# Sorting stage of a graph network: the small steps of the node norm on GpSimd in place of VectorE

### What does this kernel compute?

```python
x = x + gnn(layernorm(x), src, dst, edge_weight, ...)
x = x + ffn(layernorm(x), ...)

def layernorm(x, axis=-1, eps=1e-05):
    m = mean(x); v = var(x)
    return (x - m) / sqrt(v + eps)

def gnn(x, edge_row, edge_col, ...):
    msgs = edge_vals[:, None] * x[edge_col]
    agg = segment_sum(msgs, edge_row)
    h = (1 + eps) * x + agg
    h = bn_relu(h @ W1 + b1); h = bn_relu(h @ W2 + b2)
    return h
```

### What was edited?

The mean, the reciprocal, the shift and the clearing of the input slot leave DVE's program. GpSimd gets a program for all 25 chunks behind its index patterns. The reciprocal is written as a power: `guess` = std to the power `less`, a tile of -1, then one Newton step, guess x (2 - std x guess). Each step waits for the one before it through `Steps`, so there are six instructions a chunk in place of three. The waits on ACT's side are the same: `mean_ready` for the squares, `norm_ready` for the application. In the loop over chunks GpSimd waits before the mean for the shift of the chunk two before, its own, and before the power for the application of the chunk two before, by ACT. Nothing of the norm is tied to the groups of edges any more.

```diff
+                pool.memset(less[:], -1.0).then_inc(less_set, 1)
+                pool.wait_ge(less_set, 1)
+                steps = Steps(pool, pool_steps)
+                def means(i, s):
+                    pool.wait_ge(total_ready, i + 1)
+                    if later(i, 2):
+                        pool.wait_ge(norm_ready, i - 1)
+                        pool.sem_inc(pool_turn, 1)
+                    pool.tensor_scalar(mean[:, s], total_x[:, s], -1.0 / D, None, ALU.mult).then_inc(mean_ready, 1)
+                def scales(i, s):
+                    pool.wait_ge(std_ready, i + 1)
+                    if later(i, 2):
+                        pool.wait_ge(xn_ready, i - 1)
+                        pool.sem_inc(pool_turn, 1)
+                    steps.restart()
+                    steps.link(pool.tensor_tensor(guess[:], std[:, s], less[:], ALU.pow))
+                    steps.link(pool.tensor_tensor(miss[:], std[:, s], guess[:], ALU.mult))
+                    steps.link(pool.tensor_scalar(miss[:], miss[:], -1.0, 2.0, ALU.mult, ALU.add))
+                    steps.link(pool.tensor_tensor(rstd[:, s], guess[:], miss[:], ALU.mult))
+                    pool.tensor_tensor(lift[:, s], mean[:, s], rstd[:, s], ALU.mult).then_inc(norm_ready, 1)
+                def norm(i, s):
+                    means(i, s)
+                    scales(i, s)
+                norm(0, 0)
+                norm(1, 1)
+                with pool.Fori(1, LAST // 2, 1) as i:
+                    norm(2 * i, 0)
+                    norm(2 * i + 1, 1)
+                pool.wait_ge(xn_ready, LAST - 1)
+                pool.memset(xt[:, 0], 0.0).then_inc(slot_set, 1)
+                norm(LAST, 0)
...
-                def means(i, s):
-                    steps.restart()
-                    if i == LAST:
-                        dve.wait_ge(xn_ready, LAST - 1)
-                        dve.memset(xt[:, 0], 0.0).then_inc(slot_set, 1)
-                    dve.wait_ge(total_ready, i + 1)
-                    dve.tensor_scalar(mean[:, s], total_x[:, s], -1.0 / D, None, ALU.mult).then_inc(mean_ready, 1)
-                def scales(i, s):
-                    dve.wait_ge(std_ready, i + 1)
-                    if i >= 2:
-                        dve.wait_ge(xn_ready, i - 1)
-                    steps.link(dve.reciprocal(rstd[:, s], std[:, s]))
-                    dve.tensor_tensor(lift[:, s], mean[:, s], rstd[:, s], ALU.mult).then_inc(norm_ready, 1)
...
-                    i, phase = divmod(n - BATCH, 3)
-                    if 0 <= i < NCH and phase == 0:
-                        means(i, i % 2)
-                    if 0 <= i < NCH and phase == 2:
-                        scales(i, i % 2)
```

More of the change, by code:

```diff
@@ L245, in sort_edges @@
         lift = m.sb("lift", [P, 2, CH, 1])
+        less = m.sb("less", [P, CH, 1])
+        guess = m.sb("guess", [P, CH, 1])
+        miss = m.sb("miss", [P, CH, 1])
         eps_in = m.sb("eps_in", [P, 1])
@@ L310, in sort_edges @@
         norm_ready = m.sem("norm_ready")
+        less_set = m.sem("less_set")
+        pool_steps = m.sem("pool_steps")
         xn_ready = m.sem("xn_ready")
@@ L332, in sort_edges @@
         dve_turn = c.dve_turn
+        pool_turn = c.pool_turn
         COLS = 1 + VALS
```

### Where does the old version spend its time?

The page is one execution under the profiler, slowest core; times in us unless marked ns, Lnnn a source line. Parts: engine busy times, 40 slices in busy tenths (PEclk is TensorE's granted clock), DMA queues, the critical chain, the costliest instruction groups (busy, mean ns, idle before and its releaser), DMA issues. The chain is left out here.

```text
span 3402.4 us, 70209 instructions
## 1 busy us (share of the span) xinstructions
PE 2886.5 (85%) x20200; PEld 2410.0 (71%) x20201; DVE 2419.2 (71%) x5921; ACT 1668.3 (49%) x3267; POOL 747.4 (22%) x733
## 2 busy tenths in 40 slices
PE   4676668888888886999999999977989989679998
PEld 2232337777777776888888888755767767479998
DVE  8887547777777775888888888766565666666665
ACT  3564346666666664222222222675666666543332
POOL 1000005555555554000000000031121121212222
PEclk9998559999999998999999999998999999889999
DMA  2332017777777777999999999101334343466664
GB/s 42 110 112 71 1 37 265 300 277 288 291 291 292 293 292 283 332 334 331 328 340 341 328 340 327 27 0 36 132 138 160 143 155 139 179 216 211 214 211 145
DMA packets 214806, 710.52 MB, mean 209 GB/s; under 512 B 28495, under 2 KB 104313, under 8 KB 189514
## 3 DMA queue, kind: packets, MB, share of 16 engines
q1 hardware_dynamic: 130778, 405.55, 34.6%
q0 software_dynamic: 83952, 304.02, 23.0%
HBM read 383.91 MB, written 340.05 MB: 213 GB/s over the span
## 5 line engine op out<-in xcount | busy, mean ns | idle before, releaser
L1337 PE MATMUL coll_ps_sum<-coll_rows,coll_hot 128*128 128x256 f32 x2940 | 658.6, 381 | 23.9 <-DVE coll_hot L1272 23.3
L988 PE MATMUL send_ps_msg<-send_parts,send_pick 128*128 128x256 f32 x3584 | 555.6, 299 | 110.6 <-ACT send_msg L1028 98.4
L1337 PEld LDWEIGHTS coll_ps_sum<-coll_rows,coll_hot 128*128 128x128 f32 x2940 | 550.6, 191 | 102.4 <-DVE coll_hot L1272 27.5
L988 PEld LDWEIGHTS send_ps_msg<-send_parts,send_pick 128*128 128x128 f32 x3584 | 472.6, 197 | 132.1 <-issue 64.6
L1028 ACT ACTIVATE send_msg<-send_ps_msg 128x1024 f32<-128x1024 f32 x448 | 454.3, 1027 | 215.8 <-PE send_ps_msg L988 190.5
L843 POOL DMA_INDIRECT messages<-send_msg,send_to x448 | 476.7, 1064 | 367.4 <-ACT send_msg L1028 224.0
L891 DVE TENSOR_SCALAR send_pick<-send_ps_local,edges_down 128x512 fp32r<-128x512 f32 x448 | 334.4, 747 | 201.2 <-PE send_ps_local L976 161.1
L1272 DVE TENSOR_SCALAR coll_hot<-coll_nodes,coll_rows 128x128 f32<-128x128 f32 x1470 | 393.6, 341 | 4.7 <-issue 1.9
L1391 ACT ACTIVATE nodes_hid<-coll_ps_turned 128x256 f32 (+1 forms) x98 | 37.6, 384 | 552.3 <-PE coll_ps_turned L1169 552.3
L1934 DVE TENSOR_TENSOR gate_act_lo<-gate_act_h,gate_act_hi 128x512 fp32r<-128x512 f32 x200 | 140.6, 703 | 171.2 <-ACT gate_act_hi L1843 160.6
L2390 PE MATMUL exp_ps_y<-exp_w_hi,exp_hT_hi 128*128 x840 | 244.5, 291 | 6.2 <-DVE exp_hT_lo L2344 6.2
(11 more groups left out here) (322 smaller groups left out, 5858.9 us busy)
## 6 DMA issues: line engine op xcount, KB each, us to landing
coll_rows<-messages SPq DMA_DIRECT2D x98, 1300.0 KB, 7.4
coll_rows<-messages SPq DMA_DIRECT2D x98, 1170.0 KB, 7.5
exp_pay<-regions SPq DMA_DIRECT2D x105, 646.0 KB
send_window<-node_rows SPq DMA_DIRECT2D x112, 128.0 KB
node_rows<-sort_xn SPq DMA_DIRECT2D x25, 512.0 KB, 5.0
coll_own<-node_rows SPq DMA_DIRECT2D x98, 128.0 KB, 4.1
sort_xt<-in_x_dram SPq DMA_DIRECT2D x24, 512.0 KB, 4.4
layers_w<-in_x_dram SPq DMA_DIRECT2D x24, 384.0 KB
```

Of the source, the lines that this page charges most:

```text
L988: ins = pe.matmul(ps_msg[:, q % 2, a, :], pick[:, q * RUN + a, :], parts[:, s % 2, part, :], start=(part == 0), stop=(part == 1))
L1337: ins = pe.matmul(ps_sum[:, s, 0:D], hot_of(s, j), features(u, j), start=(j == CX), stop=(j == CJ - 1))
```

### How fast was the old version?

| what | value |
|---|---|
| median of 3 runs | 3261.31 us (3257.73 to 3261.65) |
| the profiled execution, its span from first to last instruction | 3402.4 us |
| busy in the span | PE 2886.5, DVE 2419.2, ACT 1668.3, POOL 747.4 us |
| largest groups of the sorting stage | DVE maxima L577 187.8 us, PE ranks L699 and L703 127.5 and 127.1 us, DVE tables L542 95.4 us |

### What was predicted before the run?

DVE was taken to bound the first three sorting batches, idling 1.39 us per chunk for ACT. Removing 50 us from DVE, less 3 us for POOL holding it, gave 47 us: 3261.3 to 3214 us, range 3206 to 3244 us.

### What happened to the run time?

The kernel now needs 1.6% less time.

| | before | changed |
|---|---|---|
| median, same chip | 3261.48 us (4 runs) | 3206.87 us (4 runs, 3203.09 to 3210.89) |
| ratio | | 0.984, 95% interval 0.9828 to 0.9852 |
| span of the profiled execution | 3402.4 us | 3201.3 us |

The change takes 54.6 us off; 47 us were forecast. The time lies inside the stated range of 3206 to 3244 us, but only 0.9 us from its fast end, and 1 us outside the 3208 to 3220 us of the case held likeliest. The spans of the two profiled executions differ by 201 us, far more than the medians; the last experiment shows in which stage the rest lies.

The account below looks back on a forecast made before the run.

Parts of the forecast that it names:

- the case held likeliest: Whole kernel: power takes up to 1.2 us, giving 3208 to 3220 us; chance 0.70.
- What leaves DVE: First three sorting batches: DVE loses its wait for ACT and three small instructions per chunk; 50 us gained.
- What is late next: Sorting loops without the wait: DVE itself bounds, 2.35 us a group without a gap.
- The POOL steps: Six small GpSimd instructions per chunk: plain ones 0.2 us each, 0.3 with link, the power 0.6 us.
- T: Time per chunk of the norm's chain through ACT and POOL: 8.2 us plus the power, forecast 8.8 us.
- the deadline: ACT must finish 25 chunks before the fourth batch's first threshold, about 325 us; T may be 11.0 us.
- the rival's last sentences: Long power that does not hold DVE: ACT's lateness alone, 54 us, eats the gain; 3265 us, chance 0.04.
- POOL holding DVE: Sorting loops: a running POOL step delays DVE's two-input table; 0.12 us a chunk, 3 us in all.
- the second rival: Power of several microseconds on POOL holds DVE's tables; slower, 3306 us at 5 us a power; chance 0.09.
- a power of middling length: Power of 2 us on POOL meets DVE's table in nearly every chunk; 28 us gained, 3233 us; chance 0.10.
- The clock: Rival: denser PE work or shifted starts change PE's granted clock, moving tens of us; chance 0.03, mostly faster.
- The 141 us: Profiled execution's span, 3402.4 us, exceeds the runs' median, 3261.31 us; sorting gain nevertheless taken over in full.

Follow-up runs that it names:

- the last experiment: The kernel before, unchanged, profiled a second time: span 3258.5 us, against 3402.4 us in its first profile.
- Experiments 1 and 2: 1: kernel before, reciprocal and shift one group after the mean, all on DVE, 3230.81 us; 2: changed kernel, reciprocal and shift back on DVE, 3220.88 us.
- experiment 4: Changed kernel plus one unused GpSimd product of two 128x1024 tiles per chunk, behind the shift: 3223.38 us.
- the kernel with the six fillers: Changed kernel plus six small unused PE matmuls per group in the fourth batch: 3175.37 us.
- two fillers: Changed kernel plus two small unused PE matmuls per group in the fourth batch: 3185.68 us.

### Why was the prediction right?

*What leaves DVE: right.* 50 us were taken between sums of 48.3 and 51.9; the three loops gave 50.9. That a group costs 2.35 us without the norm, read off one row late in the third batch, held for all but the first two groups of a batch (2.57 and 2.46 us), 198.4 / 84 = 2.36 us on average. Experiments 1 and 2 bear out the split that the rows gave: more than half of it was the wait for ACT, not DVE's instructions.

*What is late next: right.* DVE itself; it has no gap in the three loops, and the fourth is the same to 0.01 us.

*The POOL steps: one term mis-sized.* Plain steps 0.20 us as taken. The power is 1.04 us, not 0.6, and there is a one-time 14.31 us which was not in the sum at all. Both fell into the slack: T is 9.6 us on average, in most chunks 9.3 to 9.5, where 8.8 was forecast, ACT is done at 293.9 instead of 269, and 29.64 us are left. Three powers instead of one overrun the deadline and cost 30.9 us, so the deadline, put at T = 11 us, was a real one; a long power would have been late by this way, as the rival's last sentences have it.

*POOL holding DVE: the term that was wrong.* 3 us were set; the changed kernel shows 0 (sort_hot 0.862 to 0.881 us, before 0.867 to 0.882). Such a hold exists (experiment 4, 16.5 us), but not for a power, whose length was made the measure: the second rival, a long power that stops DVE, did not come about even at 2.9 us, and the first, a power of middling length, was priced by the same hold. The other direction, POOL waiting for a table, is there as the earlier trace rows promised (0.20 to 0.53 us).

*The clock:* it took nothing and gave nothing that the rows show. The fourth loop is the same to 0.01 us; in the three loops the granted clock is 0.97 to 0.99 instead of 0.91 to 0.97, but DVE bounds them.

*Of the 7.6 us between 47 and 54.6,* 3 are that term and 1 is the loops' 50.9 against 50. That the loops begin at 72.06 instead of 73.17 explains nothing: in the kernel with the six fillers, which is the same up to there, they begin at 73.39. The other 3 to 4 us are not shown. They lie behind the sorting stage, which gives 50.4 of the 3256.7 - 3201.3 = 55.4 us between two whole executions, and there the time moves by 9 us from profile to profile. One part repeats: from the layer stage's first cast on POOL to the gate stage's first pattern it is 92.3 to 93.1 us in all seven kernels with the power on POOL and 93.8 to 94.4 us in the five other profiles; why is open. The interval of the ratio, 48 to 56 us, covers both 50.4 and 55.4.

*The range was met by 0.9 us, and partly by luck.* Its fast end was 3209 us by the sums of the loops, and 3 us for the clock were put on top. The loops kept to their sums and the clock gave nothing; what took the time below 3209 us is the part that is not shown.

*The 141 us* between span and median, of which the prediction said that nothing in the page told where they lie, lay in the sending stage; taking the sorting stage's gain in full was right.

### What carries over to other kernels?

Small steps of one engine that are written at fixed places in another engine's program cost the wait at their place more than their own time: look in the timeline for the bracket in front of them, and first try another place (one number here gave 30 us, where the whole change gave 55), then another engine. A helper's chain may be slow as long as its end has a deadline with room; work out that room and what an extra microsecond a round does to it. And where PE stands at the lower clock for a whole stage because it waits in small gaps, try cheap work in the gaps.

### What did the runs show of the hardware that was not expected?

- GpSimd's power on tiles of 128x4 takes 1.04 us, on 128x16 2.90 us.
- With the norm on GpSimd, one of its first arithmetic instructions is long once: the first power 14.31 us (changed kernel and two fillers), or the first mean 17.79 to 17.84 us (the six other kernels), with the power behind it, where there is one, at 1.14 us. Index patterns and fills before it did not pay it. In the kernel before, GpSimd's first arithmetic instruction is the layer stage's cast, and it took 1.04 us. What decides is open.
- A GpSimd product of 128x1024 (1.89 us) delayed a VectorE instruction with two inputs in SBUF until it was through (2.00 instead of 0.87 us); a GpSimd power of 2.90 us and fills of 0.95 us did not (0.88 us at most).
- With PE's gaps filled the granted clock went from 0.50 to 0.98 over the fourth batch, where PE had been busy 83.8 of 112.9 us. With a third of the fillers it rose some 20 us into the batch in the one profiled run, and the four times spread from 3174.74 to 3208.89 us.
